# A selective-scan block on eight cores: batches of ScalarE set beside VectorE's u products, row 0 of B spread by TensorE, z projected in halves among the modulation rows

## What was changed

- ScalarE's batches: the softplus of groups 1 to 3 at steps 9, 15 and 25, the silu of the halves of z at steps 25 and 41, each now after the second decay of the step. VectorE's u products come at the head of steps 15, 25 and 41.
- The column that resets the state at a sequence's start (128 x 2 or x 4 elements) is added by ScalarE ahead of the decays, no longer by VectorE.
- Row 0 of B is spread by a TensorE product with a column of the identity, and copied into `bbc[0]` by ScalarE between the first softpluses; rows 1 to 3 still come from DRAM.
- z tiles are projected in two halves of four products in neighbouring steps, every third step from step 1 to 35. Modulation parts come at steps 20, 25, 30, 35, 38, 40, 43, 45 (before: 25, 28, ... 46), mostly in bank 0, with their weights in the same ring in the order of use. `mod_parts` has two buffers. The dt products are at steps 1 to 18 (before: 2 to 24).
- Buffers change places: the modulation rows lie in `dt_sb`, `x1` and `h2` in `hT`, `wbr` in `xc_sb`.
- The products with the gate come at steps 27, 43, 52 (before: 21, 37, 53).

```diff
-RAW_STEPS = (2, 4, 6, 8, 10, 12, 14, 16, 18, 20, 22, 24)
-SOFTPLUS_STEPS = (11, 19, 34)
+RAW_STEPS = (1, 3, 4, 6, 7, 9, 10, 12, 13, 15, 16, 18)
+SOFTPLUS_STEPS = (9, 15, 25)
+SILU_STEPS = (25, 41)
+U_STEPS = (15, 25, 41)
 GATE_STEP = 1
+GATE_STEPS = (27, 43, 52)
-MOD_STEP, MOD_GAP = 25, 3
+Z_STEPS = tuple(1 + 3 * i for i in range(KD - Z_FIRST))
+PART_STEPS = (20, 25, 30, 35, 38, 40, 43, 45)
+MOD_BANKS = (0, 0, 0, 0, 1, 0, 1, 0)
+LOAD_LAG = 1
...
-            for step in range(BR):
+            for step in range(1, BR):
                 load_b(step)
...
-                while loaded < min(W_ALL, loads_used(step) + WR):
+                while loaded < W_ALL and W_UNTIL[loaded - WR] < step - LOAD_LAG:
                     load_w(loaded)
                     loaded += 1
...
             dt_product(0)
+            dt_product(1)
+            pe.matmul(ps[6][:], idn[R:R + N, R:R + 1].to_broadcast([N, P]), nrm[R:R + N, :], start=True, stop=True).then_inc(s["row_spread"], 1)
...
-                for k in range(KH):
-                    mm = pe.matmul(ps[1][:, 0:TM], wslot(W_Z + kt)[:, k * P:(k + 1) * P], hT[:, k, M0:T],
+                for k in range(4 * part, 4 * part + 4):
+                    mm = pe.matmul(ps[1][:, 0:TM], w_slot("z", kt)[:, k * P:(k + 1) * P], hT[:, k, M0:T],
                                    start=(k == 0), stop=(k == KH - 1))
...
+            def reset_state(kt, tiles):
+
+                act.wait_ge(s["u_done"], (kt + tiles) // 2)
+                column = dt_sb[:, kt:kt + tiles, M0:M0 + 1]
+                act.activation(column, column, ACT.Identity, bias=flags[:, 1:2]).then_inc(s["dt_ready"], tiles)
...
                 if kt == 1:
+                    act.wait_ge(s["row_spread"], 1)
+                    act.activation(bbc[:, 0], ps[6][:], ACT.Copy).then_inc(s["row_copied"], 1)
+                if kt == GK - 1:
                     act.wait_ge(s["c_turned"], 1)
...
             for step in range(STEPS):
                 g, n = divmod(step, N)
-                for group in softplus_units(step):
-                    softplus(group)
+                if step == 0:
+                    reset_state(0, 2)
+                elif n == 0:
+                    reset_state(GK * g, GK)
                 decay(step, 0)
...
+                decay(step, 1)
                 for kt in dt_units(step - 2):
                     take_dt(kt)
-                decay(step, 1)
+                if step in SOFTPLUS_STEPS:
+                    softplus(1 + SOFTPLUS_STEPS.index(step))
+                if step in SILU_STEPS:
+                    silu_z(SILU_STEPS.index(step))
+                if step in SOFTPLUS_STEPS + SILU_STEPS:
+                    act.preload_act_table_set("exp_and_others")
...
             for step in range(STEPS):
                 g, n = divmod(step, N)
+                if step in U_STEPS:
+                    time_steps(1 + U_STEPS.index(step))
                 scan(GK * step)
                 scan(GK * step + 1)
...
-                for group in softplus_units(step):
-                    time_steps(group)
```

More of the change, by code:

```diff
@@ L81, in z_units @@
 def z_units(step):
-    kt, half = divmod(step - 1 + 2 * Z_FIRST, 2)
-    return [kt] if Z_FIRST <= kt < KD and half == 0 else []
+    return [(Z_FIRST + i, step - first) for i, first in enumerate(Z_STEPS) if 0 <= step - first < 2]
 def part_units(step):
-    m, i = divmod(step - MOD_STEP, MOD_GAP)
-    return [m] if 0 <= m < OTHER_MOD and i == 0 else []
+    return [PART_STEPS.index(step)] if step in PART_STEPS else []
 def sum_units(step):
-    return part_units(step - MOD_GAP)
+    return part_units(step - MOD_LAG)
 def dt_units(step):
     return [GK + RAW_STEPS.index(step)] if step in RAW_STEPS else []
-def softplus_units(step):
-    return [1 + SOFTPLUS_STEPS.index(step)] if step in SOFTPLUS_STEPS else []
 def out_units(step):
@@ L111, in out_units, with weight_order, last_use @@
     return [n - OUT_STEP] if g == NG - 1 and OUT_STEP <= n < OUT_STEP + KD - GK else []
[L114 to L118, removed]
+def weight_order():
+    order = [(step, "z", Z_FIRST + i, 0) for i, step in enumerate(Z_STEPS)]
+    order += [(step, "mod", m, i) for m, step in enumerate(PART_STEPS) for i in range(QUARTERS)]
+    order = [what[1:] for what in sorted(order)]
+    return [("x", kt, 0) for kt in range(KD)] + [("z", kt, 0) for kt in range(Z_FIRST)] + order + [("out", kt, 0) for kt in range(KD)]
+def last_use(kind, i, quarter):
+    if kind == "mod":
+        return PART_STEPS[i]
+    if kind == "out":
+        return (NG - 1) * N + OUT_STEP + i
+    return Z_STEPS[i - Z_FIRST] + 1 if kind == "z" and i >= Z_FIRST else -1
+W_ORDER = weight_order()
+W_UNTIL = [last_use(*what) for what in W_ORDER]
+W_AT = {what: i for i, what in enumerate(W_ORDER)}
+W_ALL = len(W_ORDER)
+W_EARLY = KD + WR
 def build(nc, x, ident, carry, c_row, c_cols, w_in, conv_w, conv_b, x_proj, dt_proj, dt_bias, A_log, D_param,
@@ L155, in build @@
         corner = sb("corner", [P, P])
-        mod_parts = sb("mod_parts", [P, T])
+        mod_parts = sb("mod_parts", [P, 2, T])
         ccol = sb("ccol", [P, 2, KH])
@@ L200, in build @@
         cacc = [tmp[:, i] for i in range(2)]
-        rows = hT[:].rearrange("p (r a) t -> p r (a t)", r=4)
+        rows = dt_sb[:, 0:8].rearrange("p (r a) t -> p r (a t)", r=4)
         xpw = z_sb[:, 0:KD * E // TM].rearrange("p a t -> p (a t)").rearrange("p (k e) -> p k e", e=E)
         ssq = tmp[0:E + 1, 4]
+        wbr = xc_sb[:, 12:14, 0:C]
         def vslot(i):
@@ L223, in wslot, with w_slot @@
             return wring[:, i % WR]
+        def w_slot(kind, at, quarter=0):
+            return wslot(W_AT[kind, at, quarter])
         def w_parts(kt):
@@ L231, in skv @@
             return dt_sb[:, 14, lo + i * 64:lo + i * 64 + n]
-        x1 = dt_sb[:, 0:4].rearrange("p (q a) t -> p q (a t)", q=MT)
-        h2 = dt_sb[:, 4:8].rearrange("p (q a) t -> p q (a t)", q=MT)
+        x1 = hT[:, 0:4].rearrange("p (q a) t -> p q (a t)", q=MT)
+        h2 = hT[:, 4:8].rearrange("p (q a) t -> p q (a t)", q=MT)
         h2T = dt_sb[:, 8:12].rearrange("p a (b t) -> p (a b) t", t=TM)
@@ L256, in slot_in, with b_slot_in, w_slot_in @@
             return s[f"{prefix}{i % ring}"], 16 * (i // ring + 1)
+        def b_slot_in(step):
+            return s[f"b_in{step % BR}"], 16 * (step // BR + (1 if step % BR else 0))
+        def w_slot_in(kind, at, quarter=0):
+            return slot_in("w_in", WR, W_AT[kind, at, quarter])
         @block.sync
@@ L271, in used @@
             def used(i):
[L273 to L279, removed]
+                kind, at, _ = W_ORDER[i]
+                return s[{"x": "w_split", "z": "z_mm", "mod": "mod_mm", "out": "out_used"}[kind]], at + 1
             def load_w(i):
@@ L284, in load_w @@
                     sp.wait_ge(*used(i - WR))
[L285 to L288, removed]
+                kind, at, quarter = W_ORDER[i]
+                if kind == "mod":
+                    src = w_mod[at, quarter]
+                elif kind == "out":
+                    src = w_out[at]
                 else:
-                    src = w_out[i - W_OUT]
+                    src = w_in[at + (KD if kind == "z" else 0)].rearrange("p k c -> p (k c)")
                 sem, _ = slot_in("w_in", WR, i)
@@ L297, in load_b @@
                     sp.wait_ge(s["v_ready"], GK // 2 * (step - BR + 1))
-                sem, _ = slot_in("b_in", BR, step)
+                sem, _ = b_slot_in(step)
                 sp.dma_start(bbc[:, step % BR], b_rows[step % N].partition_broadcast(P)).then_inc(sem, 16)
@@ L320, in _ @@
                 load_w(i)
-            last = [(wbr[:], W_branch), (wlg[:], W_logits), (base[:], bases.partition_broadcast(P))]
+            last = [(wlg[:], W_logits), (base[:], bases.partition_broadcast(P))]
             for dst, src in last:
                 sp.dma_start(dst, src).then_inc(s["ffn_in"], 16)
-            for i in range(W_Z, W_Z + WR):
+            for i in range(KD, W_EARLY):
                 load_w(i)
@@ L336, in _ @@
                     load_b(step + BR - 1)
-                while loaded < min(W_ALL, loads_used(step) + WR):
+                while loaded < W_ALL and W_UNTIL[loaded - WR] < step - LOAD_LAG:
                     load_w(loaded)
                     loaded += 1
+                if step == U_STEPS[-1] + 3:
+                    sp.wait_ge(s["u_done"], KD // 2)
+                    sp.dma_start(wbr, W_branch).then_inc(s["ffn_in"], 16)
                 if step == (NG - 1) * N + 1:
@@ L415, in early_z @@
                 if lo == 0:
-                    pe.wait_ge(*slot_in("w_in", WR, W_Z + kt))
+                    pe.wait_ge(*w_slot_in("z", kt))
                     if kt >= Z_HEAD:
@@ L446, in _ @@
             mm.then_inc(s["c_turned"], 1)
-            for kt in range(1, GK):
+            for kt in range(2, GK):
                 dt_product(kt)
@@ L498, in turn_last_y, with project_z @@
                     mm.then_inc(s["y_turned"], 1)
```

(80 more changed lines are left out.)

25 lines of the change are left out of this document (7 added, 18 removed).

## The program it belongs to

```python
mod = (silu(c) @ wmod).reshape(4, 6, 1, -1)          # six rows of modulation per batch entry
h = layernorm(x) * (1 + ca) + sa
# the first block, on h:
x, z = split(h @ in_proj_w)                            # 2048 channels each
xc = silu(causal_conv4(x) + conv_b)
ssm = xc @ x_proj_w.T                                  # 64 for dt, 16 B, 16 C, each through an rmsnorm
dt = softplus(dt_r @ dt_proj_w.T + dt_bias)
def step(h, inp):                                      # per token; state is 2048 channels x N=16
    h = exp(dt * A) * h + dt * B * x
    y = einsum('bdn,bn->bd', h, C)
y = (ys + D * xc) * silu(z)
out = y @ out_proj_w.T
# then a second block on layernorm(x + ga*out), with 50 Sinkhorn iterations on 4x4 matrices
```

## The kernel as it stood

| | before |
|---|---|
| time, median of 3 | 647.18 us (646.6 to 649.2) |
| profiled execution, its own time | 645.09 us |
| its span on the slowest core | 643.3 us (cores: 636.8 to 643.3) |
| VectorE busy | 526.2 us, 82% |
| TensorE busy | 462.9 us, 72% |
| GpSimd busy | 381.0 us, 59% |
| ScalarE busy | 331.9 us, 52% |
| granted clock of TensorE, mean | 0.89 |

### Profiler output for the unedited kernel

How to read it: one execution, slowest core, us unless ns; L and a number is a source line. 1 busy time by engine, 2 the same in 40 slices (tenths; PEclk the granted TensorE clock), 3 DMA queues, 4 the chain that set the end, 5 groups by cost and what they waited for, 6 DMA issues and landing times. The chain is left out here.

```text
span 643.3 us, 6443 instructions; the slowest of 8 cores (636.8 to 643.3 us)
## 1 busy us (share of the span) xinstructions
PE 462.9 (72%) x1864; PEld 291.1 (45%) x1864; DVE 526.2 (82%) x1158; ACT 331.9 (52%) x539; POOL 381.0 (59%) x169
## 2 busy tenths in 40 slices
PE   2599899999699789789784787774678779350004
PEld 0376677776566556456342443333433434340003
DVE  4797654424899799599994999999999979799997
ACT  2322322236688878958889578884444421240002
POOL 0637333103989779479987598998778800097000
PEclk9999899999799999889998789997699999575557
DMA  8998322105354435322877067767143310000001
GB/s 222 322 341 241 117 88 93 39 1 151 84 128 106 92 65 112 79 69 73 194 200 207 31 162 200 195 217 193 33 135 143 114 66 0 1 2 1 1 1 65
DMA packets 25254, 73.73 MB, mean 115 GB/s; under 512 B 4019, under 2 KB 4403, under 8 KB 24132
## 3 DMA queue, kind: packets, MB, share of 16 engines
q1 hardware_dynamic: 25220, 73.33, 40.6%
HBM read 72.24 MB, written 1.08 MB: 114 GB/s over the span
## 5 line engine op out<-in xcount | busy, mean ns | idle before, releaser
L848 POOL TENSOR_TENSOR vy<-u_sb,bbc 128x1024 f32<-128x1024 f32 x128 | 303.5, 2399 | 95.5 <-DVE hring L988 50.7
L988 DVE TENSOR_TENSOR_SCAN hring<-bank_pair,vy 128x512 f32<-128x512 f32 x256 | 294.8, 1207 | 33.6 <-issue 19.2
L730 ACT ACTIVATE bank_pair<-dt_sb,alog 128x512 f32<-128x512 f32 x256 | 175.9, 690 | 89.9 <-DVE hring L988 88.8
L467 PE MATMUL bank<-idn,hring 128*128 128x128 f32 x512 | 76.5, 297 | 69.0 <-DVE hring L988 69.0
L467 PEld LDWEIGHTS bank<-idn,hring 128*128 128x128 f32 x512 | 61.5, 151 | 111.8 <-DVE hring L988 108.4
L374 PE MATMUL bank<-hT_part,w_parts 128*128 128x512 f32 x384 | 99.4, 414 | 4.8 <-POOL hT_part L830 4.3
L481 PE MATMUL bank<-tmp,idn 128*128 128x512 f32 x192 | 98.7, 640 | 3.4 <-DVE zth L1007 3.4
L374 PEld LDWEIGHTS bank<-hT_part,w_parts 128*128 128x128 f32 x384 | 73.2, 193 | 28.5 <-POOL hT_part L830 6.3
L823 POOL TENSOR_TENSOR w_parts<-wring,w_parts 128x1024 fp32r<-128x1024 f32 x16 | 38.6, 2418 | 53.7 <-DVE w_parts L918 33.5
L711 ACT ACTIVATE tmp<-bank,ccm 128x512 f32<-128x512 f32 x96 | 64.7, 674 | 0.0
L545 PE MATMUL bank<-wring,z_sb 128*128 128x512 f32 x128 | 58.3, 602 | 1.7 <-DVE z_sb L1027 1.7
(11 more groups left out here) (150 smaller groups left out, 506.5 us busy)
## 6 DMA issues: line engine op xcount, KB each, us to landing
wring<-in_w_in SPq DMA_DIRECT2D x32, 512.0 KB, 4.7
bbc<-b_rows SPq DMA_DIRECT2D x64, 256.0 KB, 6.9
wring<-in_w_mod SPq DMA_DIRECT2D x32, 512.0 KB, 6.2
dt_sb<-in_w_mod_cols SPq DMA_DIRECT2D x8, 1024.0 KB, 14.2
wring<-in_w_out SPq DMA_DIRECT2D x16, 512.0 KB, 3.7
vy<-in_x SPq DMA_DIRECT2D x4, 512.0 KB, 7.9
u_sb<-in_x SPq DMA_DIRECT2D x1, 1024.0 KB, 13.2
out_y<-dt_sb SPq DMA_DIRECT2D x2, 512.0 KB, 3.0
```

Of the source, the lines that this page charges most:

```text
L467: mm = pe.transpose(ps[4 + tt][:, j * P:(j + 1) * P], hring[:, (GK * step + j) % HR, M0 + tt * P:M0 + (tt + 1) * P], idn[:])
L730: act.activation(ps[6 + i % 2][:], dt_sb[:, kt, :], ACT.Exp, scale=alog[:, kt, n:n + 1]).then_inc(s["da_ready"], 1)
L848: pool.tensor_tensor(vy[:, i % VR:i % VR + 2], u_sb[:, kt % UR:kt % UR + 2], b, ALU.mult).then_inc(s["v_ready"], 1)
L988: dve.tensor_tensor_scan(hring[:, i % HR], ps[6 + i % 2][:], vslot(i), 0.0, ALU.mult, ALU.add).then_inc(s["scan_done"], 1)
```

## On the chip

Run time went down by 2.3%.

The changed kernel takes 631.9 us, median of 4 runs (631.44 to 633.08); the kernel before took 647.68 us beside it (646.6 to 649.2, 4 runs). The ratio is 0.9768, 95% interval 0.9746 to 0.9791: 15.8 us less. The profiled execution took 631.78 us with a span of 630.0 us on its slowest core, where before it was 645.09 and 643.3: 13.3 us less in what the traces can show.

A forecast was written before the change was run, and what follows sets the result against it. The prediction took the chain of the 256 scans on VectorE, with its forced stops, as the bound, GpSimd almost at the same pace. Savings of 12.7, 2.1 and 2.9 + 2 made 19.7 us, less 3 for collisions: 630.5 us, between 623 and 640.

The forecast's parts named there:

- The stops at the batches: ScalarE's batches holding up the scans, 18.1 us in all: covered by VectorE's u products and two scans, 12.7 us saved.
- z in halves: TensorE's z tiles: the 2.90 us stop in step 3 vanishes, perhaps 0.2 us in some ten later steps; 2.9 + 2 saved.
- The start: Row 0 of B through TensorE and ScalarE: first scan moves from 157.56 to about 155.5 us, 2.1 saved.
- The collisions: 3 us set against the gain: GpSimd's pace binding between u products, and weight slots refilled for modulation parts two steps apart.
- the strongest way to a slower kernel: Weight refills at steps 38 to 40 and 43 to 45 too late, TensorE standing some 9 us in each: about 648 us.

## Review

### Why the prediction was right, and where its sum was not

The forecast was 630.5 us from 647.2, the measurement 631.9 from 647.7. The direction, the size and the leading mechanism were right; the sum under it holds one term of the wrong sign and one that was far too small. Experiments below are told by the median span of the cores whose mean granted clock was 0.88 or more ("cores with full clock"), since on the chips of the experiments many cores had less; there the kernel before took 637.3 to 637.6 us and the changed one 627.8.

**The main cause of the outcome** is that VectorE makes the products u while ScalarE works off a batch, and most of this is lost again unless z is projected in halves. With u made one step ahead of the batches, all else as in the changed kernel, cores with full clock took 639.4 us instead of 627.8: the 11.6 us are more than the whole gain on such cores (637.3 to 627.8). With z in one piece, all else as changed, they took 638.7, or 635.4 with TensorE's dt products (the raw time steps) kept out of z's steps. With only the batches and dt products moved, in the kernel before, they took 639.9 against 637.6. So the batches moved alone gained nothing, the rest without the overlap nothing either (it carries the 3.1 us that row 0 of B spread by TensorE, "the spread row", costs, see below), and together they gain 9.5 us. With z in one piece but the dt products elsewhere 1.9 us of gain were left.

**The stops at the batches: mechanism right, size a little too good.** The prediction had 18.1 us in which ScalarE's batches stop the scans (4.42, 6.07, 7.62) become 4.4 + 1 + 0, a gain of 12.7 us. Measured were 4.42 at step 9, 1.96 at step 15, 2.96 at step 25 and nothing at step 41, 9.3 in all, a gain of 8.8 us; against the kernel with u one step early, where the three covered batches stopped the scans for 16.2 us, they now stop them for 4.9. At step 15 the cover was shorter than reckoned: GpSimd stood waiting for these very products, and without GpSimd beside it VectorE made them in 2.53 us instead of 4.64. That is not lost, since those 2.1 us are time of VectorE's own. At step 25 the batch ran 7.75 us behind about 7.2 us of u and two scans, and ScalarE had a z copy, a modulation copy and a decay to make before the next scan. A second stop of 2.68 us came two steps later, which nothing in the forecast had: TensorE had stood idle for 8.85 us during the batch, and then had its clock at half.

```profile
302.60:307.00 4.40, 4.36 (x12) 2.81 (x13) 4.39 (x4) 3.76 (x6) 4.27 (x2) 0.50 0.00 0
```

In this window of the changed kernel (busy time of PE, PEld, DVE, ACT, POOL, then granted clock) TensorE was at 0.50, which is 1.2 GHz, and eight transposes took 1.97 us instead of 1.04. The Trainium skill, in "TensorE: Matmul & The Clock Gate", part 1, says that after an idle spell the array runs at 1.2 GHz; by that rule, the trace agrees here. The backlog met a z half and a modulation part, and ScalarE waited 2.88 us for the transposes. How much of this is the clock and how much the modulation part was not tried; with u one step early the same stop stood there, 2.64 us.

**z in halves: right that it helps, far too small.** It was priced at 4.9 us, from one stop of 2.90 us in step 3 and 0.2 us for some ten steps. The reading of the stop was right: in the kernel before, ScalarE stood for the z tile there, and not VectorE for GpSimd, as the wait of VectorE is labelled.

```profile
175.59 0.38 ACT L693 ACTIVATE z_sb<-bank 128x256 f32<-128x256 f32 x1 [3.43 <-PE bank L505]
```

In step 3 stops of 1.27 us are left of the 2.90, and steps 4 to 8 fell from 24.6 to 22.9 us. But putting z back in one piece in the changed kernel cost 10.9 us. The price had been read in the old order, where dt products and z tiles took turns. The new dt order, which the hidden batches require, brings them together up to step 16, and there a whole z tile stops the scans by 1.95 us; that explains 3.3 us of it. The other 7.6 us remain with the dt products kept out of z's steps, and most of them fall in steps 25 to 47 (125.0 us on one core, against about 120 in the changed kernel), where z tiles, modulation parts and the double batch meet. Which of these it is stays open. So both the price of a whole tile in a step and the addition failed: the terms were summed as if each stood alone.

**The start: the wrong sign.** The prediction gave row 0 by TensorE 2.1 us of gain, because v waited for B out of DRAM. v did start earlier (4.2 instead of 7.8 us after the normalized rows), but the first scan hangs on ScalarE's first decay too, and came no earlier (9.4 us after the rows, 9.2 before, medians of eight cores). TensorE's extra product and the new order push back what follows, the third and fourth dt product and the early z products, behind which the first transposes stand; and in every trace with the spread row TensorE's clock fell to 0.50 meanwhile, which it did in none without it, so that, comparing one core of each kernel, the same 38 z products took 10.84 us instead of 8.47. With row 0 from DRAM, all else as changed, step 4 began 28.2 us after the normalized rows instead of 30.8, and cores with full clock took 624.7 us instead of 627.8 in the same session. An earlier run of the same kernel took 623.2. So this part costs 3.1 us, and its term was wrong by 5.2. It hides what the rest of the change gains at the start: from the normalized rows to step 4 it took 30.4 us before, 30.8 after and 28.2 without the spread row.

**The collisions: too little, and elsewhere than thought.** 3 us had been set aside for GpSimd's pace and for the weights of the modulation parts, and the strongest way to a slower kernel was that these weights come too late. TensorE waited once for them, for 2.8 us on the profiled core, and no stop of the scans stands there. What was paid instead is the 2.68 us after step 25 and the 3.1 us of the spread row, 5.8 in all.

**The close total is partly luck.** The sum gave 16.7 us of gain and 15.8 were measured, but its terms were off in both directions: the start by 5.2 us and the batches and collisions too good, z in halves too small. On another chip, with the same two kernels, the gain was 9.5 us on cores with full clock.

**What the profile can't divide.** Between the two profiled executions lie 13.3 us, between the medians 15.8; the other executions of the kernel before were up to 4 us longer than its profiled one. ScalarE's reset column and the new order of the modulation rows were not tried by themselves; together with z in halves, and without the overlap, they are in the kernel that took 639.4 us.

### What to carry to other kernels

When one engine stops the chain for a batch, give the chain's own engine work that must be done anyway at just that step; here that took the stops at three batches from 16.2 to 4.9 us. But ask what the new order wants earlier, and from whom: here it was TensorE's dt products, and where they shared a step with a whole z tile, the overlap brought nothing; it paid once the z tiles were cut in halves. An earlier start of one input is worth only what the other inputs of the same instruction leave of it; look at what the new work pushes back on the engine that does it, and at that engine's clock.

### What the runs showed of the hardware that was not expected

- VectorE's product of two SBUF tensors, 128x1024 fp32, took 1.26 us where GpSimd mostly stood (2.53 for two) and 2.3 to 2.5 us where GpSimd ran (4.50 to 5.05 for two), while the scans, with one input in PSUM, kept 1.12 to 1.15 us beside it. The Trainium skill, in "GPSIMD Engine Reference", section "Specifications", notes that GpSimd shares its SBUF interfaces with VectorE, in contention with VectorE instructions that have two SBUF inputs; the trace agrees with that.
- A change of ScalarE's table took 1.28 us, and the next activation began 0.01 to 0.02 us later.
- A lower granted clock on some cores hits the steps that are dense on TensorE: in one execution of the changed kernel steps 4 to 8 took 22.9 us on the four cores with a mean clock of 0.89 and 26.9 us on the four with 0.82, while steps 48 to 62 took 88.1 to 88.7 us on all eight.
- A fall of the clock doesn't need an idle TensorE: in that execution a core had 0.81 from 180 to 200 us with TensorE busy for all of the 20 us, and at the start of the scans another had 0.59 over 5 us with TensorE busy for all of them.
- The lower clock need not hold for a whole die: with the batches alone moved, cores 6 and 7 had 0.81 from 180 to 300 us, and cores 4 and 5 of the same die 0.96.
